# Layer-1 attention of a two-layer kernel: the order of three engines' work inside a step, and at both ends of the loop

**Profile.** How to read it: one execution, slowest core, us unless ns; L and a number is a source line. 1 busy time by engine, 2 the same in 40 slices (tenths; PEclk the granted TensorE clock), 3 DMA queues, 4 the chain that set the end, 5 groups by cost and what they waited for, 6 DMA issues and landing times.

```text
span 1300.5 us, 19076 instructions
## 1 busy us (share of the span) xinstructions
PE 1160.2 (89%) x6550; PEld 971.6 (75%) x6550; DVE 931.9 (72%) x1829; ACT 650.2 (50%) x1194; POOL 326.5 (25%) x284
## 2 busy tenths in 40 slices
PE   6699998678859996989669999999999999999988
PEld 6588886466548885677568888888888888888866
DVE  4667775578676886996567777777777777777774
ACT  4477775256411111533346565665656565565641
POOL 2566664576200000000302112121211112121122
PEclk9799999799879998899789999999999999999999
DMA  5000000343100001100302122212212122211102
GB/s 210 1 1 0 0 0 1 118 130 106 39 25 1 0 0 43 46 1 0 110 14 69 54 70 58 74 58 62 70 54 78 50 67 65 69 63 54 62 26 73
DMA packets 42926, 65.73 MB, mean 51 GB/s; under 512 B 14032, under 2 KB 16976, under 8 KB 42848
## 3 DMA queue, kind: packets, MB, share of 16 engines
q1 hardware_dynamic: 40256, 56.27, 13.8%
q0 software_dynamic: 2592, 8.46, 2.2%
HBM read 58.48 MB, written 6.09 MB: 50 GB/s over the span
## 4 chain that ended last, share of the span: by engine, by line
PE 26%; ACT 12%; DVE 9%; issue 4%; DMA 1%; SPq 0%; DVEq 0%
PE ps L31 8%; PE ps L33 8%; PE ps L32 8%; DVE T L2071 3%; DVE Pl L2230 3%; ACT Ph L2038 3%; ACT SW L1967 3%; ACT E L2031 3%; ACT E L2036 3%; PE ps L1847 2%; PE ps L1848 1%; DMA over_sums<-den_row 1%; DMA raw_in<-in_Wqkv 0%; DVE XTl L2149 0%; DVE xh L2144 0%
## 5 line engine op out<-in xcount | busy, mean ns | idle before, releaser
L1967 ACT ACTIVATE SW<-ps 64x512 f32<-64x512 f32 x128 | 75.9, 593 | 90.9 <-DVE T L2071 89.4
L2218 DVE TENSOR_TENSOR E<-E,bias 128x512 f32<-128x512 f32 x64 | 44.3, 693 | 78.6 <-ACT E L2031 78.6
L551 POOL TENSOR_TENSOR PTl<-PT,PTh 128x512 fp32r<-128x512 f32 x64 | 82.4, 1289 | 61.8 <-ACT PTh L479 61.8
L2230 DVE TENSOR_TENSOR Pl<-E,Ph 128x512 fp32r<-128x512 f32 x64 | 44.5, 695 | 65.4 <-ACT Ph L2038 65.2
L2031 ACT ACTIVATE E<-ps 128x512 f32<-128x512 f32 x64 | 38.2, 597 | 98.6 <-PE ps L33 98.5
L31 PE MATMUL ps<-XTh,Wi0h 128*128 128x256 f32 x256 | 74.1, 289 | 0.0
L32 PE MATMUL ps<-XTl,Wi0h 128*128 128x256 f32 x256 | 73.8, 288 | 0.0
L33 PE MATMUL ps<-XTh,Wi0l 128*128 128x256 f32 x256 | 73.7, 288 | 0.0
L33 PE MATMUL ps<-XTh,Wi1l 128*128 128x256 f32 x256 | 72.4, 283 | 0.0
L32 PE MATMUL ps<-XTl,Wi1h 128*128 128x256 f32 x256 | 72.4, 283 | 0.0
L31 PE MATMUL ps<-XTh,Wi1h 128*128 128x256 f32 x256 | 72.3, 283 | 0.0
(11 more groups left out here) (353 smaller groups left out, 4069.7 us busy)
## 6 DMA issues: line engine op xcount, KB each, us to landing
over_sums<-den_row SPq DMA_DIRECT2D x64, 256.0 KB, 3.7
stage<-in_Wqkv SPq DMA_DIRECT2D x30, 384.0 KB, 4.2
stage<-in_Wo SPq DMA_DIRECT2D x28, 256.0 KB, 4.0
ctx_in<-in_ctx SPq DMA_DIRECT2D x8, 256.0 KB, 5.4
X<-in_x SPq DMA_DIRECT2D x1, 2048.0 KB, 10.7
w_down_quantized<-H SPq DMA_DIRECT2D x8, 256.0 KB, 2.0
wdT<-w_down_quantized SPq DMA_DIRECT2D x2, 1024.0 KB, 6.3
out_x<-X SPq DMA_DIRECT2D x8, 256.0 KB, 2.0
```

The source lines that it names most:

```text
L551: pool.tensor_tensor(by_group(PTs[1], g), by_head(PT[:, g % 2]), by_group(PTs[0], g).bitcast(F32), ALU.subtract).then_inc(pt_lo, 1)
L1967: act.activation(SW[to * HF:(to + 1) * HF], psQ(half)[(1 - to) * HF:(2 - to) * HF], ACT.Copy)\
L2218: dve.tensor_tensor(E[:].rearrange("p (j q) -> p j q", j=J1), E[:].rearrange("p (j q) -> p j q", j=J1), bias[:].unsqueeze(1).broadcast_to( ...
L2230: dve.tensor_tensor(Pl[:], E[:], Ph[:].bitcast(F32), ALU.subtract).then_inc(S["p_lo"], 1)
```

**Starting point.**

- measured, median of 3 runs: 1301.4 us (1299.57 to 1303.69)
- profiled execution: 1302.24 us, span 1300.5 us
- TensorE (PE) busy: 1160.2 us, 89% of the span
- weight loads (PEld) busy: 971.6 us, 75%
- VectorE (DVE) busy: 931.9 us, 72%
- ScalarE (ACT) busy: 650.2 us, 50%
- GpSimd (POOL) busy: 326.5 us, 25%
- PE busy from 827 to 903 us: 74.28 of 76 us, granted clock 1.00
- PE busy from 655 to 664 us: 4.22 of 9 us, granted clock 0.80
- PE busy from 1258 to 1300 us: 33.95 of 42 us, granted clock 0.96

**Task.**

```python
x = x + xattn0(layernorm(x), ctx)
x = x + ffn0(layernorm(x))
# layer 1: 8 batches of 128 rows, 32 query heads and 8 key heads of 128
q = rope((layernorm(x) @ Wq).reshape(b, t, 32, 128))
k = rope((ctx @ Wk).reshape(b, t, 8, 128)); v = (ctx @ Wv).reshape(b, t, 8, 128)
logits = 30 * tanh(q k^T * 0.0884 / 30); logits = where(mask, logits, -1e30)
x = x + (softmax(logits) @ v).reshape(b, t, 4096) @ Wo
# layer 1 feed-forward: one dequantized 512 x 512 weight
x = x + layernorm(x) @ w.T + bias
```

**Change tried.** Four things move. On ScalarE the first copy of `swap` goes behind P's high half, next to the second; on VectorE the multiply of the swapped half (`q_second`) goes behind the low half of V. In the first two steps TensorE does the queries ahead of `weigh`, no longer behind it. Rows 6 and 7 of x are turned one in step 0 and one in step 1, both through PSUM bank 7, and their copies stand behind the copy of the sums. At the end the high and low halves of feed-forward row 3 come ahead of the last step's normalisation.

```diff
--- before.py
+++ after.py
@@ -1711,7 +1711,7 @@
 
         m8, live = sb("m8", [P, P], mybir.dt.uint8), sb("live", [P, 1])
         m, q_bias, live_rope = A[:, 0], A[:, 1], A[:, 2:4]
-        psX = lambda b: ps[:, 5 + b % 2, :]
+        psX = lambda b: ps[:, 5 + b % 2 if b < 6 else 7, :]
         psM = ps[:, 4, 0:P]
         psR = ps[:, 3, 0:2 * P].rearrange("p (n q) -> p n q", n=2)
 
@@ -1864,11 +1864,10 @@
                         output(s - 2)
                     if follows(s, 1):
                         turn_k(s + 1)
-                    if first_step(s):
-                        turn_x(6)
-                        turn_x(7)
-                        pe.wait_ge(S["xt_lo"], B)
-                    weigh(s, u)
+                    if s < 2:
+                        turn_x(6 + s)
+                    else:
+                        weigh(s, u)
                     if follows(s, HALVES):
                         ahead = b + HALVES
                         n3, pair, half = n if ahead < B else 1 - n, ahead % B // 2, ahead % 2
@@ -1877,6 +1876,9 @@
                             pe.wait_ge(S["w_lo"], (g + 1) * SLICES + KC)
 
                         pe.wait_ge(S["q_two"], s + 2)
+                        if s < B - HALVES:
+
+                            pe.wait_ge(S["xt_lo"], 2 * pair + 2)
                         project_q(n3, pair, half, 0)
                         project_q(n3, pair, half, 1).then_inc(S["q_psum"], 1)
                     elif s == STEPS - 3:
@@ -1911,7 +1915,7 @@
                 def turn_x(b):
                     pe.wait_ge(S["xh_ready"], b + 1)
                     if b >= 2:
-                        pe.wait_ge(S["xt_lo"], b - 1)
+                        pe.wait_ge(S["xt_lo"], b if b == 7 else b - 1)
                     for k in range(KC):
                         last = pe.transpose(psX(b)[:, k * P:(k + 1) * P], xh[b % 2][:, k * P:(k + 1) * P], ident[:])
                     last.then_inc(S["xt_psum"], 1)
@@ -2030,13 +2034,12 @@
                     act.wait_ge(S["s_psum"], s + 1)
                     act.activation(E[:], psS, ACT.Tanh, scale=MULT / CAP).then_inc(S["tanh_ready"], 1)
                     ahead = (b + 2) % B
-                    if follows(s, 2):
-                        swap(s + 2, ahead % 2, 0)
                     act.wait_ge(S["masked"], s + 1)
                     act.activation(E[:], E[:], ACT.Exp, scale=CAP).then_inc(S["exp_ready"], 1)
                     act.wait_ge(S["exp_ready"], s + 1)
                     act.activation(Ph[:], E[:], ACT.Copy).then_inc(S["p_hi"], 1)
                     if follows(s, 2):
+                        swap(s + 2, ahead % 2, 0)
                         swap(s + 2, ahead % 2, 1)
                     if follows(s, 1):
                         v_high(s + 1, 1 - u)
@@ -2044,10 +2047,9 @@
                         split_hi(act, group, group % 2, w)
                     if follows(s, 1):
                         k_high(s + 1)
-                    if first_step(s):
-                        x_high(6)
-                        x_high(7)
                     sums_out(s)
+                    if s < 2:
+                        x_high(6 + s)
                     if follows(s, 2):
                         q_high(s + 2, ahead // 2 % 2, ahead % 2)
                     if s:
@@ -2056,8 +2058,9 @@
                         ffn_high(s - (STEPS - 3))
 
                 steps(act, body)
+                ffn_high(3)
                 turned_high(STEPS - 1)
-                for r in range(3, B):
+                for r in range(4, B):
                     ffn_high(r)
 
             @block.vector
@@ -2228,19 +2231,17 @@
                         ffn_normalize(s - STEPS + 4)
                     dve.wait_ge(S["p_hi"], s + 1)
                     dve.tensor_tensor(Pl[:], E[:], Ph[:].bitcast(F32), ALU.subtract).then_inc(S["p_lo"], 1)
-                    if first_step(s):
-                        x_low(6)
-                        x_low(7)
-                    if follows(s, 2):
-                        q_second(s + 2)
                     if follows(s, 1):
                         v_low(s + 1, 1 - u)
                     if follows(s, 2):
+                        q_second(s + 2)
                         q_add(s + 2)
                     if follows(s, 1):
                         k_low(s + 1)
                     if s >= 2:
                         add(s - 2)
+                    else:
+                        x_low(6 + s)
                     if s:
                         normalize(s - 1)
                     if follows(s, 2):
@@ -2261,9 +2262,9 @@
                 add(STEPS - 2)
                 ffn_stats(6)
                 ffn_moments(6)
+                ffn_low(3)
                 normalize(STEPS - 1)
                 turned_low(STEPS - 1)
-                ffn_low(3)
                 ffn_add(2)
                 ffn_normalize(5)
                 ffn_low(4)
```

**Estimate beforehand.** TensorE was taken to set the pace of the 64 steps. Gains of 14 us (P's low half), 1.5 us (first steps) and 2.8 us (end), about 18 us, gave 1283 us, range 1277 to 1291.

**Effect.** The edit cost 1.2% of the run time.

The changed kernel takes 1315.76 us (median of 4 runs, 1315.7 to 1317.27) beside 1301.05 us for the kernel before: 14.7 us slower, a ratio of 1.0117, 95% interval 1.0102 to 1.0133. Forecast were 1283 us, so the direction was wrong.

What follows compares the result with a forecast made beforehand.

Steps and rivals of the forecast that it cites:

- the query rotation "should not come later relative to TensorE": Middle steps: swaps end about half a microsecond earlier, so the rotation feeding the next step's scores is no later against TensorE.
- P's low half: Middle steps: TensorE's wait for it, about 0.27 us each and 17.3 us in all, vanishes, gaining 13 to 15 us.
- The ends: First steps: net gain 1 to 2 us, summed as 1.5; loop end: row 3's low-half wait goes, 2.8 us.
- the 2.4 us wait in the third step: Third step's scores: copies, a normalisation and low queries in line before them give about 3 us back.
- The way to slower: Middle steps: later swaps delay the rotation, TensorE waits 0.4 us, 64 steps lose 8 us, near 1305 us; slower 0.03.

**Why the forecast of a faster kernel was wrong.**

**The main cause.** The kernel became 14.7 us slower because VectorE's addition of the rotated queries now starts just behind GpSimd's subtraction of the weights and is held until 0.55 us after that ends: 1.82 us on average in place of 0.68. Putting V's low half back between the multiply and the addition, and nothing else, gave 1273.3 us, against 1315.8 with the change and 1301 before. So this one place in VectorE's order is worth 42.5 us, 0.71 us in each of the 60 middle steps. With the order left as changed, shortening GpSimd's instruction to 0.32 us gave 1277.5 us (one run), and letting it wait for the addition gave 1278.8 us. Both take the hold off the addition by another way, and both take the loss away.

The mechanism by the rows: an operation of VectorE with both operands in SBUF (`T<-T,SW`, `QT1l<-T,QT1h`) is not done until 0.55 us after GpSimd's subtraction ends, if that started first; wherever such an operation was lengthened, in the traces of all six kernels, the distance was this, within 0.02 us. Operations beside it that take an operand from PSUM keep their 0.68 us. If VectorE starts first, GpSimd pays: the 512-wide subtraction took 1.61 us in the kernel before, as its page shows, and 1.31 in the changed one.

```profile
L1697 POOL TENSOR_TENSOR Wo11l<-stage,Wo11h 128x512 fp32r<-128x512 f32 x16 | 25.8, 1612 | 123.2 <-ACT KT1h L1981 123.2
```

The Trainium skill, "SBUF — State Buffer", section "Who interferes with whom", states that a VectorE instruction with two SBUF inputs contends with a GpSimd instruction that reads SBUF, for a port pair held exclusively. The traces agree, with 0.68 us for the addition alone against 1.6 and 2.35 us behind the 512- and 768-wide subtractions; they show the hold, not the port itself.

**The step that failed: the query rotation "should not come later relative to TensorE".** It rested on the swaps ending half a microsecond earlier, which they do. But the rotation's multiply had also been moved behind V's low half, which needs V's high half, which ScalarE copies only behind both swaps. VectorE idled 0.84 us there. Counted from the step's tanh, the addition therefore stayed where it was, at 5.2 us, while all that hangs on the earlier exp came 0.47 us earlier: TensorE's sums (4.52 us before, 4.05 after) and GpSimd's subtraction (5.63 and 5.16 in the steps with 768 columns). So the addition fell from 0.43 us ahead of GpSimd's start to 0.05 us behind it (in the steps with 512 columns from 0.22 ahead to 0.26 behind), and the hold put its end 0.9 to 1.8 us later than before. With V's low half put back, addition and subtraction come forward together, to 4.73 and 5.16 us. GpSimd was left out of the sum altogether, though in the trace before its subtraction runs in 60 of the 64 steps, starts between the two operations that it can hold, and already stretched the second of them, the low half of the queries, to 0.95 us in 27 steps.

**P's low half.** That TensorE's wait for it would vanish was right: 63 waits became 3, and 2 with V's low half put back. Its size was too small. The forecast counted 13 to 15 us, from the idle time in the list of waits. With V's low half put back, a middle step fell from 9.44 to 9.08 us, and 60 x 0.36 is 21.5 us. The transpose of the keys and the two matmuls of the sums, in the kernel before and then with V's low half put back:

```profile
901.97 0.27 PE L1827 MATMUL ps<-ident,K 128*128 128x128 f32 x1
902.45 0.39 PE L1847 MATMUL ps<-Ph,ones 128*8 128x512 f32 x1 [0.21 <-DVE Pl L2230]
902.68 0.39 PE L1848 MATMUL ps<-Pl,ones 128*8 128x512 f32 x1
```

```profile
901.25 0.27 PE L1827 MATMUL ps<-ident,K 128*128 128x128 f32 x1
901.28 0.48 PE L1847 MATMUL ps<-Ph,ones 128*8 128x512 f32 x1
901.59 0.40 PE L1848 MATMUL ps<-Pl,ones 128*8 128x512 f32 x1
```

From the transpose to the second matmul it is 0.71 us with the wait and 0.34 without, so the wait cost 0.37 us. The list counts it from the modelled end of the transpose (901.97 + 0.27 = 902.24), and so showed 0.21 of this.

**The ends.** Forecast were 1.5 us at the start of the loop and 2.8 at its end. With only the changes at these two ends, and the middle steps as before, the kernel took 1294.4 us, 6.5 us less than before. From the last tanh to the end of the span the time fell by 4.7 us, not 2.8. The wait itself is 2.8 of these. In the kernel before, right after it (TensorE stood idle from 1274.75 to 1277.58 us), the granted clock was at its lower level, 1.2 GHz, for 3.4 us (columns: window, its length, busy time of PE, PEld, DVE, ACT and POOL, granted clock, DMA share, GB/s):

```profile
1278.10:1281.50 3.40, 3.40 (x10) 2.64 (x9) 2.02 (x3) 0.00 (x0) 1.28 (x1) 0.51 0.20 77
```

In the changed kernel, without the wait, it stayed at 2.4 GHz to the end (1.00 in place of 0.96 for the stretch), and TensorE's busy time for the same 149 matmuls was 32.11 in place of 33.95 us, which is the other 1.8 us. At the start the third tanh came 1.65 us earlier with the ends alone, and the 2.4 us wait in the third step was there as forecast (3 us).

**The way to slower.** It had been named as later swaps that make TensorE wait for the low queries. TensorE did wait for the low queries; the later swaps were not the reason. With the swaps just as late and V's low half put back, the kernel is faster than before by 27.5 us.

**The account.** Middle steps 60 x (9.794 - 9.439) = +21.3 us, ends -6.5 us: together +14.8, measured +14.7. With V's low half put back: 60 x (9.080 - 9.439) = -21.5, ends -6.5: -28.0, measured -27.5. Within a step, the hold makes nearly all of the difference. With the subtraction short and VectorE still idling for V's high half, a step from the 17th tanh to the 57th takes 9.07 us, against 9.06 with V's low half put back and 9.81 in the changed kernel. The 4 us by which that kernel is still slower lie for the most part between the third and the ninth tanh (3.7 us more there), where the subtraction had been left whole. When GpSimd waits for the addition instead, 5.5 us remain, and there the low half of the queries is held, to 1.22 us in the steps with 768 columns.

**What to carry to other kernels.**

Before two operations of VectorE change places, look at what GpSimd starts near them: here an operation with both inputs in SBUF that started 0.2 or 0.4 us ahead of a GpSimd subtraction took its own time, and one that started 0.05 us behind it took the subtraction's too. Look at this also when a third engine gets faster: GpSimd may be released by it and come forward, past an operation that has not moved. Where the mean of a group grows at an unchanged shape, look for what runs beside it: here the addition's end lay at a constant distance behind the end of GpSimd's instruction, and that told what held it. A wait's idle time in the list can be less than the wait costs; the distance between the starts of the matmuls on either side measures it.

**What the runs showed of the hardware that was not expected.**

VectorE's held operation ends a constant 0.55 us after GpSimd's subtraction, 0.13 us less than its 0.68 us alone, whether GpSimd's instruction took 0.32, 1.31, 1.85 or 1.96 us. The profile counts the hold as busy time of the held engine: the addition's mean rose from 682 to 1815 ns, and VectorE's busy share from 72 to 76%. With V's low half put back, TensorE was busy for 76.00 of 76 us from 827 to 903 us, at a granted clock of 1.00.
